# A graph layer's match of messages to nodes, as one VectorE instruction of 1,024 columns in place of two of 512

### Which function is being tuned?

```python
h = relu(layernorm(x))
e = concat([h[src], h[dst], edge_attr, node_vec[src], node_vec[dst]])
messages = silu(e @ mW1 + mb1) @ mW2 + mb2
aggregated = segment_sum(messages, dst, num_segments=50000)
u = silu(concat([h, aggregated, node_vec]) @ uW1 + ub1)
out = x + layernorm(h + u @ uW2 + ub2) * gamma + beta
```

### Which lines change?

In the main loop, wherever the step has a previous node step, the two calls of `match_nodes`, each one instruction of 4 tiles with its own wait for its four message windows, become one instruction of 8 tiles that waits for all eight windows. It raises `match_ready` by 2 at its end, where each half raised it by 1. TensorE's waits (2n + 1 for the first half, 2n + 2 for the second) are as before. The first node step, and the last ones after the edges are done, keep two instructions.

```diff
--- before.py
+++ after.py
@@ -913,21 +913,22 @@
                     if j % HALF == HALF - 1:
                         last.then_inc(centred_ready, 1)
 
-                def match_nodes(half):
+                def match_nodes(half, halves=1):
 
                     if not k:
                         return
                     if it.mode == WHOLE:
-                        dve.wait_ge(msg_loaded[k.half][half], 16 * HALF * (k.fills2 + 1))
+                        for h in range(half, half + halves):
+                            dve.wait_ge(msg_loaded[k.half][h], 16 * HALF * (k.fills2 + 1))
                     if half == 0:
                         wait(dve, hidden_n_summed, 2 * k.n - 2)
                         if isinstance(k.n, int) and k.n == 0:
                             dve.wait_ge(iota_loaded, 16)
-                    tiles = slice(half * HALF, (half + 1) * HALF)
+                    tiles = slice(half * HALF, (half + halves) * HALF)
                     V.scalar_tensor_tensor(match[k.half][0:WINDOW, tiles, :], iota[0:WINDOW, tiles, :],
                                            const[0:WINDOW, bass.ds(C_BASE + N_TILES * k.n, 1)],
-                                           msg_in[k.half][0:WINDOW, tiles, H:H + 1].broadcast_to([WINDOW, HALF, P]),
-                                           ALU.add, ALU.is_equal).then_inc(match_ready, 1)
+                                           msg_in[k.half][0:WINDOW, tiles, H:H + 1].broadcast_to([WINDOW, halves * HALF, P]),
+                                           ALU.add, ALU.is_equal).then_inc(match_ready, halves)
 
                 def finish(j):
 
@@ -1012,8 +1013,11 @@
                         y_stat(j)
                         finish(j)
                         finish(j + 1)
-                    match_nodes(0)
-                    match_nodes(1)
+                    if prev:
+                        match_nodes(0, 2)
+                    else:
+                        match_nodes(0)
+                        match_nodes(1)
                     for j in range(N_TILES):
                         centre(j)
                 if nxt and it.begins_nodes():
```

### What does the profiler show before the change?

One profiled execution on the slowest core, in us unless ns is written; L12 is line 12 of the kernel. 1 busy time (PEld: TensorE's weight loads), 2 busy tenths in 40 slices (PEclk: granted clock), 3 DMA queues, 4 the chain that ended last, 5 costly groups with the idle time before them and its releaser, 6 DMA issues.

```text
span 1049.5 us, 16119 instructions
## 1 busy us (share of the span) xinstructions
PE 670.1 (64%) x3713; PEld 495.9 (47%) x3760; DVE 595.0 (57%) x2087; ACT 545.5 (52%) x1201; POOL 378.1 (36%) x397
## 2 busy tenths in 40 slices
PE   4067477586467485594854855836758649367894
PEld 2035365365355363463643644625536437355673
DVE  4334376476465384473664744836538448366678
ACT  2047367475356274472843653735645537356673
POOL 7550532542541523514325325144153251441200
PEclk9587798897787796887976977878778678798898
DMA  7132344453443343443534434434434344353433
GB/s 192 43 87 72 89 139 119 109 163 94 109 136 114 95 137 87 124 120 96 158 97 108 126 92 120 118 88 138 115 110 128 93 115 120 88 145 110 127 113 101
DMA packets 92207, 119.03 MB, mean 113 GB/s; under 512 B 20250, under 2 KB 65749, under 8 KB 92168
## 3 DMA queue, kind: packets, MB, share of 16 engines
q1 hardware_dynamic: 64868, 44.03, 15.7%
q10 hardware_dynamic: 14756, 48.66, 12.7%
q0 software_dynamic: 12544, 25.92, 12.0%
HBM read 79.63 MB, written 38.70 MB: 113 GB/s over the span
## 4 chain that ended last, share of the span: by engine, by line
PE 43%; another core or an unknown queue 34%; ACT 8%; issue 8%; DVE 5%; DMA 1%; ACTq 1%; SPq 0%; DVEq 0%
PE ps_e L535 5%; PE ps_upd L629 5%; PE ps_e L571 5%; PE ps_e L536 5%; PE ps_hid L617 5%; PE ps_hid L614 5%; ACT ends_norm L706 4%; PE ps_e L539 4%; PE ps_t L559 4%; PE ps_t L582 3%; PE ps_upd L631 2%; DVE stats L900 1%; ACT x_norm L706 1%; ACT ends_t L767 1%
## 5 line engine op out<-in xcount | busy, mean ns | idle before, releaser
L474 POOL DMA_INDIRECT ends_in<-in_rows,end_idx x392 | 377.0, 962 | 601.7 <-issue 417.4
L900 DVE BATCH_NORM_STATS2 stats<-ps_upd 128x6 f32<-128x256 f32 x196 | 81.7, 424 | 380.1 <-remote 311.4
L629 PE MATMUL ps_upd<-w_out,hidden_n 128*128 128x128 f32 x784 | 119.0, 301 | 171.7 <-ACT hidden_n L808 156.8
L629 PEld LDWEIGHTS ps_upd<-w_out,hidden_n 128*128 128x128 f32 x784 | 107.4, 212 | 176.7 <-issue 176.2
L808 ACT ACTIVATE hidden_n<-ps_hid,node_bias 128x512 f32<-128x512 f32 x98 | 66.6, 681 | 225.2 <-remote 177.1
L706 ACT ACTIVATE ends_norm<-ends_in,minus,rstd 128x128 f32<-128x128 f32 x392 | 159.9, 481 | 0.5 <-DVE minus L1074 0.5
L706 ACT ACTIVATE x_norm<-x_in,minus,rstd 128x128 f32<-128x128 f32 x392 | 155.5, 482 | 0.0
L535 PE MATMUL ps_e<-ends_t,w_src 128*128 128x512 f32 x98 | 69.4, 798 | 122.6 <-ACT ends_t L767 109.9
L617 PEld LDWEIGHTS ps_hid<-match,msg_in 113*128 113x128 f32 x784 | 105.2, 196 | 51.7 <-issue 43.8
L767 ACT ACTIVATE ends_t<-ps_t 128x1024 f32<-128x1024 f32 x49 | 50.2, 1024 | 147.4 <-remote 137.2
L952 DVE SCALAR_TENSOR_TENSOR y_out<-centred,rstd,x_beta 128x128 f32<-128x128 f32 x372 | 110.4, 339 | 0.1
(11 more groups left out here) (88 smaller groups left out, 780.1 us busy)
## 6 DMA issues: line engine op xcount, KB each, us to landing
out<-y_out ACTq DMA_DIRECT2D x48, 512.0 KB, 2.9
x_in<-in_x_steps ACTq DMA_DIRECT2D x44, 512.0 KB
msg_in<-msgs SPq DMA_DIRECT2D x392, 56.4 KB, 2.8
msgs<-msg SPq DMA_DIRECT2D x49, 258.0 KB, 2.5
ends_in<-in_rows,end_idx POOLq DMA_INDIRECT x392
feat_t<-in_attr SPq DMA_DIRECT2D x25, 128.0 KB, 2.3
x_in<-in_x_steps SPq DMA_DIRECT2D x5, 512.0 KB
feat_t<-coords SPq DMA_DIRECT2D x98, 2.0 KB
```

The lines of the kernel that those rows point to most:

```text
L474: nc.gpsimd.indirect_dma_start(out=dst, out_offset=None, in_=rows, in_offset=bass.IndirectOffsetOnAxis(ap=end_idx[s.slot // 2][:, s.slot % ...
L629: nc.tensor.matmul(ps_upd[:, cols(j)], hidden_n[:, cols(j)], w_out[:, :], start=j == tiles[0], stop=False)
L900: return V.bn_stats(into[:, c:c + 2, :].rearrange("p c s -> p (c s)"), tiles.rearrange("p t f -> p f t"))
```

### How fast was the old version?

| | |
|---|---|
| time, median of 3 | 1055.4 us (1038.72 to 1065.31) |
| the profiled execution: its time, its span | 1051.3 us, 1049.5 us |
| TensorE matmuls busy | 670.1 us (64%) |
| VectorE busy | 595.0 us (57%) |
| ScalarE busy | 545.5 us (52%) |
| GpSimd busy (the gathers, 392 of 962 ns: 377.0 us) | 378.1 us (36%) |
| mean granted clock of TensorE | 0.816 |
| chain that ended last | TensorE 43%, another core or an unknown queue 34%, ScalarE 8%, issue 8%, VectorE 5% |

### Did it help?

The edit cost 1.4% of the run time.

| | before | after |
|---|---|---|
| first chip: median (lowest to highest) | 1055.5 us (1038.72 to 1065.31), 10 runs | 1059.15 us (1053.95 to 1065.01), 10 runs |
| the same two kernels on another chip | 1047.29 us (1037.99 to 1059.49), 17 runs | 1042.46 us (1034.43 to 1050.47), 12 runs |
| profiled execution, span | 1049.5 us | 1055.2 us |
| VectorE busy | 595.0 us | 589.3 us |
| granted clock of TensorE | 0.816 | 0.807 |

The first ratio was 1.0136, interval 1.0077 to 1.0194; on the other chip it was 0.9951, interval 0.9908 to 0.9993. A ratio counts only runs within 1.5% of the fastest run of their kernel, which leaves out the upper part of the spread of the kernel before, so the first ratio is larger than that of the medians (1.0035). The sign isn't the same on two chips: the change makes no difference that holds. The runs of one kernel alone spread over 11 to 27 us.

A forecast was written before the change was run, and what follows sets the result against it. The prediction took the pair of edge steps, about 42 us with its stall beside 16 gathers, to set the time. Longer waits of plus 3 to 9 us less 0 to 2 us saved gave about plus 4: 1059 us, range 1041 to 1074.

The forecast's parts named there:

- the change is worth under 2%: Whole kernel: chance 0.88 for within 2%, 0.05 for faster and 0.07 for slower by over 2%.
- The stalls beside the gathers set the time: Main loop: a pair of edge steps, about 42 us, sets the time; VectorE waits 311.4 us in 22 pieces before update statistics.
- One instruction of 1,024 columns takes 1.35 to 1.42 us and saves 2 us in all, in 48 steps: VectorE's match: one instruction replaces two taking 1.41 us, saving at most 0.05 us a step, most hidden in idle time.
- TensorE's waits for the match are 10, 7.8 us in all, and each grows by 0.7 us: TensorE's first-half aggregation waits for the whole match: plus 7 us, and a few near misses may add 2.
- The waits for the message rows hardly grow: VectorE's match: its 35.7 us in 10 waits hardly grow, as the second half waited for the same rows before centring.
- These waits pass through to the end, plus 3 to 9 us less 0 to 2, about plus 4: Whole kernel: longer TensorE waits less VectorE's saving add about 4 us to the time.
- The strongest way to slower, 0.7 us exposed in all 48 steps, 1089 us: TensorE's wait for the match: exposed in every step it adds 34 us, about 1089 us; slower by over 2% had chance 0.07.

### Why the time was as predicted, and why the reasons weren't

The prediction was 1059 us, a little above the kernel before and within 2% of it. The time was 1059.15 us on one chip; beside the kernel before on another it was 1042.46 us against 1047.29 us. That the change is worth under 2% was right. That it costs 4 us isn't borne out: the ratio was 1.0136 (1.0077 to 1.0194) once and 0.9951 (0.9908 to 0.9993) the other time.

**The main cause of the outcome.** The change moves VectorE's work by tenths of a microsecond in each step, 5.7 us in all, while the length of a pair of steps is set mostly by something larger: how much work TensorE and ScalarE still get through beside GpSimd's run of 16 gathers before all wait (the stall). The mark of it is ScalarE's silu on the second half of a node step, which waits for a signal from TensorE. In the kernel before, a pair in which it started in time was 39.66 us long on average, and a late one, in which it started over 3 us behind the silu on the first half, 41.63 us; in the changed kernel 39.31 and 42.47 us. Of 21 pairs, 17 were late before and 15 after, so the change left this nearly as it was. The 21 pairs took 6.5 us more in the trace after, 0.31 us each, and the count of late pairs doesn't explain these 6.5 us; they are less than the runs of one kernel spread.

That this is a lever was shown from outside: a memset of 0.97 us on GpSimd behind the second gather of each pair, with VectorE's program untouched, left 1 late pair of 21, took ScalarE's unnamed waits before the silus of the node steps from 177.1 to 2.9 us, and made the kernel 980.44 us beside 1047.29 us. From the end of the stall (the first work of VectorE or ScalarE behind the last gather) to the next gathers a pair then took 15.1 us on average, in place of 18.5. Not all of the gain is counted by late pairs: 16 fewer, at the 2.0 us between the two kinds, make 32 us of the 70 us between the two spans (1049.5 us on the first chip and 979.1 us on the other). The granted clock of TensorE rose too, from 0.816 to 0.845, but its busy time fell only from 670.1 us in 3,713 records to 656.8 us in 3,760. At one mean length for the records that are missing that is 22 us, an estimate, and less than a third of the 70.

Step by step:

- *The stalls beside the gathers set the time.* Right, but not the whole. The prediction took the 311.4 us of waits before the update's statistics as a fixed thing between which the match has to fit. They aren't fixed: how far the step gets ahead of the stall decides how much is left behind it (15.0 us to the next gathers in one pair, 18.7 us in another).
- *One instruction of 1,024 columns takes 1.35 to 1.42 us and saves 2 us in all, in 48 steps.* Mis-sized: it took 1.279 us and stood in 44 steps, and VectorE's busy time fell by 5.7 us.
- *TensorE's waits for the match are 10, 7.8 us in all, and each grows by 0.7 us.* The sum came out, 14.5 us, but of other parts: there were 18, and the one followed through grew by 0.53 us (0.84 to 1.37), the difference of 1.28 and 0.74 us.
- *The waits for the message rows hardly grow.* Wrong: 35.7 us in 10 pieces became 50.6 us in 26. The windows of the two halves land some time apart, and the first match used to run in that time; at 517.54 the single one waited 0.87 us. The prediction looked only at when the centring of the update, VectorE's next work, could go on.
- *These waits pass through to the end, plus 3 to 9 us less 0 to 2, about plus 4.* This is the step that failed. The middle of that sum is plus 5, and no run shows that such waits add up to time. The changed kernel with 1.28 us of useless compare ahead of every match had TensorE wait 44.5 us for it, and took 1041.84 us beside 1056.04 us for the kernel before. With two short matches that both wait for all rows the time was 1038.31 us, and 1041.84 us with both signals given by the second. By the prediction's sum all three would have been slower than the kernel before, and none was. These kernels also lengthened the first gather of a pair (1.65, 1.27 and 1.32 us on average in place of 1.07), so they show what lateness and hold come to together, and not that a late match is free. Between the last two, which differ in the signal alone, TensorE waited 11.7 us more (26.5 and 14.8 us) for 3.5 us of time, which is within their spread.
- *The strongest way to slower, 0.7 us exposed in all 48 steps, 1089 us.* Not seen: TensorE waited for the match 18 times, 14.5 us in all, and the time was far from 1089 us.

So the agreement with 1059.15 us is partly chance: several small terms in a sum that doesn't carry to the end, and a spread of 11 to 27 us for one kernel.

**What stays open.** Why TensorE's signals come late while gathers run isn't shown, only that they do and that a pause of a microsecond at one place frees them. Nor is it shown that signals are what is slowed: in the kernel before SyncE's eight loads took 15.32 us beside the gathers and 3.97 us away from them, and TensorE's transposes came one at a time, 1 us and more apart. Why three useless statistics instructions, which held no gather themselves, still made the changed kernel 1026.1 us beside 1047.29 us for the kernel before is explained only in part. What a late match costs by itself isn't isolated. The kernels with two matches waiting for all rows and the changed kernel were not measured on one chip, so whether one instruction or two is better under that wait is open as well.

### What carries over to other kernels?

Where a profile shows all engines idle together beside one engine's burst, find out what sets how far they get before it, ahead of counting tenths of a microsecond on any of them: here 1 us of pause in the burst was worth 6.4%, and the change in question nothing that held. Take a small delay to a sum only after asking whether the next stall swallows it; the test is to add a larger one on purpose, and to look at what else the addition moves. And when one kernel's own runs spread over 20 us, a difference of 4 us between medians on one chip is no result until it comes back on another.

### What did the runs show of the hardware that I had not expected?

- While a run of indirect gathers was issued, waits on TensorE ended late: ScalarE's second silu began at 482.19 for a sum that ended at 473.2, a copy at 492.06 for transposes that ended at 474.1. SyncE's eight loads took 15.32 us beside the gathers, and 3.97 us away from them.
- A compare on VectorE with two inputs in SBUF held a gather: it took 1.72 us where one compare had started 0.38 us ahead of it, and 3.10 us where a second one followed, beside 0.94 us; a statistics instruction with one input didn't hold it (0.94 us).
- Added idle or useless work went with times 1.25% to 7.4% under the kernel before, depending much on where it fell: the changed kernel took 1041.84 us with the compare ahead of the match and 973.47 us with the same compare behind match and centring, both beside 1056.04 us for the kernel before.
- One compare of 112 x 1,024 took 1.279 us and one of 112 x 512 0.744 us: 0.535 us for each 512 columns, and 0.21 us for the instruction.
